# Node tiles summed in order of their chunk counts, with dense work interleaved into the first two aggregations

### What is the reference?

```python
xn = _layernorm(x)                       # block 0
x = x + gnn0(xn) + linear_attention0(xn) # 8 heads of 32, feature map elu + 1
x = x + dense_moe(_layernorm(x))         # 8 experts, all of them, gated by softmax
xn = _layernorm(x)                       # block 1
x = x + gnn1(xn) + attention1(xn)        # messages h_all[edge_type, src] summed by dst
x = x + top2_moe(_layernorm(x))          # 8 experts, the best two

def gnn0(x):                             # twice, with W0, b0 and W1, b1
    neigh = segment_sum(vals[:, None] * x[cols], rows)   # vals: 1 / degree
    return relu(concatenate([x, neigh], 1) @ W.T + b)

def dense_moe(x):
    h = relu(bn(x @ W1[e] + b1)); h = relu(bn(h @ W2[e] + b2))
    return sum_e(w[e] * (h @ Wo[e] + bo[e]))
```

### Which lines change?

The sort now numbers the tiles' chunks in ascending order of the tiles' chunk counts. The first k + 1 tiles of that order then have at most 415(k + 1)/25 chunks, so the chunk after which a tile's sum is done (`DONE`) is a constant. The order itself is data: `PERM` holds the places of the tiles, and engines read them into registers. Loops over chunks are written out. Attention's key/value part and its query part both go beside the first aggregation, at every eighth chunk, with the first dense layer tile by tile; rows of the next table are stored per tile. The second dense layer and the feed-forward (groups of 1, 2, 3, 4, 4, 4, 4, 3 tiles) go beside the second aggregation, in an order that `pace()` lays down when the program is built. The ring has 16 places instead of 32, the one-hots 8 instead of 16; gathers read their indices without a copy; the feed-forward's products with `Wo` take turns in one bank instead of four. The third aggregation uses two banks instead of four. The reload of the scattered slots is issued behind the stores of `hall`, not ahead of them.

```diff
-CH = 32
-HOTS = 16
+RING = 16
+HOTS = 8
+DONE = [NCH * (k + 1) // NT for k in range(NT)]
+MEAN, TURNED, PRODUCTS, ROWS = 0, 2, 4, 6
+END = NCH + 12
+GROUPS = [(0, 1), (1, 2), (3, 3), (6, 4), (10, 4), (14, 4), (18, 4), (22, 3)]
...
+def pace():
+    at, t, c = {}, 0.0, 0
+    for name, weight, need in pieces():
+        while c < END and (c < need or c + 4 <= t):
+            t = max(t, c + 4) + (0.48 if c < NCH else 0.13)
+            c += 1
+        t += weight
+        at[name] = c
+    return at
...
             def gather(layer, table, cols):
-                with pool.Fori(0, TURNS) as i:
-                    for q in range(CH // PART):
-
-                        wait_alone(pool, idx_ready, (i + TURNS * layer) * (CH // PART) + (q + 1))
-                        for s in range(q * PART, (q + 1) * PART):
-                            pool.indirect_dma_start(out=ring[:, s, 0:cols], out_offset=None, in_=table,
-                                                    in_offset=bass.IndirectOffsetOnAxis(ap=idxb[:, s:s + 1], axis=0)
-                                                    ).then_inc(gathered[s], 16)
+                for c in range(NCH):
+                    at = NCH * layer + c
+                    if at >= RING:
+                        pool.wait_ge(summed, at - RING + 1)
+                    pool.indirect_dma_start(out=ring[:, at % RING, 0:cols], out_offset=None, in_=table,
+                                            in_offset=bass.IndirectOffsetOnAxis(ap=IDX[layer // 2][:, c:c + 1], axis=0)
+                                            ).then_inc(gathered[at % RING], 16)
             gather(0, table0[:, :], ROW)
             barrier()
-            barrier()
-            barrier()
             gather(1, table1[:, :], D)
-            barrier(wait=False)
...
+            for k in range(NT):
+                sp.wait_ge(S["gnn_row_ready"], k + READY)
+                sp.dma_start(table1[ds(place[k], P), :], row0[k % 2]).then_inc(row_stored[k % 2], 16)
+                if k + 2 < NT:
+                    own_rows(0, k + 2)
...
-            sp.wait_ge(slot_stored, 16 * EC)
-            sp.dma_start(LOC[1][:, :], slots1.rearrange("(p c) a -> p (c a)", c=SLOTS)).then_inc(slots_loaded, 16)
             hall_v = hall.rearrange("(r n) d -> n r d", n=N)
...
+            sp.wait_ge(slot_stored, 16 * EC)
+            sp.dma_start(LOC[1][:, :], slots1.rearrange("(p c) a -> p (c a)", c=SLOTS)).then_inc(slots_loaded, 16)
...
+            def chunk(layer, c, cols, banks):
+                at = NCH * layer + c
+                pe.wait_ge(hot_ready, at + 1)
+                pe.wait_ge(gathered[at % RING], 16 * (at // RING + 1))
+                if at > 1:
+                    pe.wait_ge(added, at - 1)
+                pe.matmul(bank[banks[at % 2]][:, 0:cols], hot[:, at % HOTS, :], ring[:, at % RING, 0:cols],
+                          start=True, stop=True).then_inc(summed, 1)
...
-            aggregate(0, DS, [0, 1], {1: kv_T, 4: kv_products, 12: kv_sums})
...
-            dense(0)
...
-            aggregate(1, D, [0, 1], {0: q_T, 2: q_products, 7: q_kv, 11: q_outT, 13: q_out})
-            barrier()
-            dense(1)
+            for c in range(END):
+                t, step = divmod(c, 8)
+                if step == 0 and 0 < t <= NT:
+                    kv_sums(t - 1, (t - 1) % 2)
...
+                if c >= QAT:
+                    t, step = divmod(c - QAT, 8)
+                    if step == 0 and t < NT:
+                        q_T(t, t % 2)
...
+                for k in range(NT):
+                    if c == DONE[k] + TURNED:
+                        cat_T(0, k)
+                    if c == DONE[k] + PRODUCTS:
+                        cat_products(0, k)
+                if c < NCH:
+                    chunk(0, c, DS, (0, 1))
...
+            def upto(n):
+                while done[0] < n:
+                    c = done[0]
+                    for k in range(NT):
+                        if c == DONE[k] + TURNED:
+                            cat_T(1, k)
+                        if c == DONE[k] + PRODUCTS:
+                            cat_products(1, k)
+                    if c < NCH:
+                        chunk(1, c, D, (6, 7))
+                    done[0] += 1
...
                 def third(e):
-                    pe.wait_ge(S["ffn_second_relu"], g * 16 + (2 * e + 1 + READY))
-                    pe.wait_ge(S["ffn_expert_added"], g * NE + e + 1)
-                    for j in range(T_):
-                        for k in range(2):
-                            mm = pe.matmul(bank[4 + j // 2][:, (j % 2) * D:(j % 2 + 1) * D], h2[e % 2][:, k, j * P:(j + 1) * P],
-                                           wo[:, e, k, :], start=(k == 0), stop=(k == 1))
-                    mm.then_inc(S["ffn_third_products"], 1)
+                    i = g * NE + e
+                    pe.wait_ge(S["ffn_second_relu"], 2 * i + 2)
+                    for h, js in enumerate(halves(T_)):
+                        upto(AT["third", g, e, h])
+                        bank_free()
+                        for j in js:
+                            for k in range(2):
+                                mm = pe.matmul(bank[4][:, (j % 2) * D:(j % 2 + 1) * D], h2[i % 2][:, k, j * P:(j + 1) * P],
+                                               wo[:, e, k, :], start=(k == 0), stop=(k == 1))
+                        mm.then_inc(S["ffn_bank_filled"], 1)
```

More of the change, by code:

```diff
@@ L66, with halves, pieces, first @@
 ds = bass.ds
+DONE = [NCH * (k + 1) // NT for k in range(NT)]
+MEAN, TURNED, PRODUCTS, ROWS = 0, 2, 4, 6
+END = NCH + 12
+GROUPS = [(0, 1), (1, 2), (3, 3), (6, 4), (10, 4), (14, 4), (18, 4), (22, 3)]
+NG = len(GROUPS)
+def halves(n):
+    return [range(a, min(a + 2, n)) for a in range(0, n, 2)]
+def pieces():
+    for g, (a, n) in enumerate(GROUPS):
+        ready = DONE[a + n - 1] + 12
+        w = 0.76 * n / GT
+        if g == 0:
+            yield ("turn", 0), w, ready
+        yield ("logits", g), 0.4, 0
+        def first(x):
+            for m in range(2):
+                for k in range(2):
+                    yield ("first", g, x, m, k), w, 0
+        def second(x):
+            for m in range(2):
+                for k in range(2):
+                    yield ("second", g, x, m, k), w, 0
+        def third(x):
+            for h, js in enumerate(halves(n)):
+                need = DONE[sum(GROUPS[g + 1]) - 1] + 12 if (x, h) == (NE - 2, 0) and g + 1 < NG else 0
+                yield ("third", g, x, h), 0.76 * len(js) / 2, need
+        yield from first(0)
+        yield from first(1)
+        yield from second(0)
+        yield ("gates", g), 0.3, 0
+        for x in range(2, NE):
+            yield from first(x)
+            yield from second(x - 1)
+            yield from third(x - 2)
+            if x == 4:
+                for h, js in enumerate(halves(n)):
+                    yield ("bias", g, h), 0.2 * len(js), 0
+        yield from second(NE - 1)
+        yield from third(NE - 2)
+        if g + 1 < NG:
+            yield ("turn", g + 1), 0.76, 0
+        yield from third(NE - 1)
+def pace():
[7 more added lines that the diff above has]
+    return at
+AT = pace()
+TURNS = [name for name, _, _ in pieces() if name[0] in ("logits", "gates", "third", "bias")]
+THIRD = [max(u + 1 for u, name in enumerate(TURNS) if name[:3] == ("third", g, x)) for g in range(NG) for x in range(NE)]
 class Steps:
@@ new lines, in own_rows @@
+            def own_rows(layer, k):
+                table, dst = (table0, own) if layer == 0 else (table1, own1)
+                sp.wait_ge(S["gnn_transposed"], NT * layer + k + FREE)
+                sp.dma_start(dst[k % 2], table[ds(place[k], P), 0:D]).then_inc(own_in[k % 2], 16)
+            for e in range(NE):
+                sp.dma_start(w1[:, e, :, :], T["L0_ffn_W1"][e].rearrange("(k p) n -> p k n", p=P)).then_inc(w1_in, 16)
+            own_rows(0, 0)
+            own_rows(0, 1)
+            for k in range(NT):
[3 more added lines that the diff above has]
+                    own_rows(0, k + 2)
@@ L750, in _ @@
             moved(0, [RA[:, 3500 + SLOTS * k:3500 + SLOTS * (k + 1)] for k in range(6)])
-            for q in range(CH // PART):
-                indices(0, 0, q)
+            st.wait()
+            dve.drain().then_inc(idx_ready, 1)
             edge_values()
@@ L771, in _, with onehot @@
             barrier()
-            def onehot(n, i, s):
-                dve.tensor_scalar(hot[:, s % HOTS, :], iota[:, 0:P], LOC[n][:, ds(i * CH + s, 1)], None, ALU.is_equal
+            def onehot(layer, c):
+                at = NCH * layer + c
+                dve.tensor_scalar(hot[:, at % HOTS, :], iota[:, 0:P], LOC[layer // 2][:, c:c + 1], None, ALU.is_equal
                                   ).then_inc(hot_ready, 1)
[L779 to L792, removed]
-                        dve.wait_ge(summed, at + 1)
-                        dve.wait_ge(added, at + PSB)
```

(198 more changed lines are left out.)

560 lines of the change are left out of this document (321 added, 239 removed).

### What does the profiler show before the change?

The page is one execution under the profiler, slowest core; times in us unless marked ns, Lnnn a source line. Parts: engine busy times, 40 slices in busy tenths (PEclk is TensorE's granted clock), DMA queues, the critical chain, the costliest instruction groups (busy, mean ns, idle before and its releaser), DMA issues. The chain is left out here.

```text
span 3345.7 us, 43090 instructions
## 1 busy us (share of the span) xinstructions
PE 2704.4 (81%) x9099; PEld 1524.3 (46%) x9100; DVE 1663.7 (50%) x5292; ACT 702.6 (21%) x1490; POOL 1820.7 (54%) x1774
## 2 busy tenths in 40 slices
PE   0897777777967777779999999899968788876997
PEld 0222343443644444445556655544434344444654
DVE  7998655654266666643212211333345555545332
ACT  1894100000200001012332223333200000021221
POOL 0003777776067777767777777000067777732554
PEclk9998888887989989889999999999977777757999
DMA  4001333334043333352000000122233333364332
GB/s 125 0 0 43 105 106 106 105 106 92 0 126 104 104 103 103 102 126 52 1 1 1 1 1 2 41 88 94 83 89 105 104 105 104 104 158 126 52 52 38
DMA packets 146758, 247.48 MB, mean 74 GB/s; under 512 B 38304, under 2 KB 101403, under 8 KB 146459
## 3 DMA queue, kind: packets, MB, share of 16 engines
q0 software_dynamic: 83456, 178.93, 22.2%
q1 hardware_dynamic: 63259, 68.07, 6.2%
HBM read 200.94 MB, written 46.43 MB: 74 GB/s over the span
## 5 line engine op out<-in xcount | busy, mean ns | idle before, releaser
L1455 PE MATMUL bank<-WA 128*128 128x256 f32 (+1 forms) x2496 | 986.0, 494 | 402.4 <-issue 139.8
L501 POOL DMA_INDIRECT WA<-table,idxb x832 | 800.7, 962 | 656.5 <-DVE idxb L597 406.0
L1455 PEld LDWEIGHTS bank<-WA 128*128 128x128 f32 x2496 | 467.8, 227 | 876.2 <-DVE WA L776 522.0
L501 POOL DMA_INDIRECT WA<-hall,idxb x416 | 396.6, 953 | 479.4 <-DVE idxb L597 352.9
L514 POOL DMA_INDIRECT slots<-LOC,IDX x400 | 471.4, 1178 | 154.4 <-issue 142.2
L798 DVE TENSOR_TENSOR AGG<-AGG,bank 128x258 f32 (+1 forms) x832 | 351.0, 422 | 395.6 <-PE bank L1455 377.4
L776 DVE TENSOR_SCALAR WA<-iota,LOC 128x128 f32<-128x128 f32 x1248 | 366.4, 297 | 0.1
L798 DVE TENSOR_TENSOR X<-X,bank 128x256 f32 x416 | 175.2, 421 | 254.0 <-PE bank L1455 249.5
L924 DVE SCALAR_TENSOR_TENSOR X<-bank,RA,X 128x256 f32 (+1 forms) x200 | 83.5, 478 | 354.7 <-PE bank L1538 354.7
L1246 ACT ACTIVATE RA<-bank,sc 128x512 f32<-128x512 f32 (+1 forms) x224 | 163.7, 732 | 363.3 <-PE bank L1520 238.8
L1346 PE MATMUL bank<-RA 125*128 125x416 f16 x800 | 183.3, 345 | 19.4 <-DVE RA L724 12.5
(11 more groups left out here) (313 smaller groups left out, 2956.6 us busy)
## 6 DMA issues: line engine op xcount, KB each, us to landing
hall<-RA SPq DMA_DIRECT2D x24, 1024.0 KB, 4.4
WA<-table,idxb POOLq DMA_INDIRECT x832, 2.8
WA<-in_L_ffn_W SPq DMA_DIRECT2D x16, 512.0 KB
WA<-hall,idxb POOLq DMA_INDIRECT x416, 2.8
table<-XN SPq DMA_DIRECT2D x2, 3200.0 KB, 13.6
slots<-LOC,IDX POOLq DMA_INDIRECT x400
WA<-in_L_ffn_W SPq DMA_DIRECT2D x16, 256.0 KB
table<-XN SPq DMA_DIRECT2D x1, 3250.0 KB, 11.7
```

The costliest lines, as they stand in the source:

```text
L501: pool.indirect_dma_start(out=ring[:, s, 0:cols], out_offset=None, in_=table, in_offset=bass.IndirectOffsetOnAxis(ap=idxb[:, s:s + 1], axis=0)
L1455: pe.matmul(bank[banks[s % len(banks)]][:, 0:cols], hot[:, s % HOTS, :], ring[:, s, 0:cols], start=True, stop=True).then_inc(summed, 1)
```

### How long did it take before?

| | us |
|---|---|
| median of three runs | 3345.03 |
| lowest, highest | 3343.24, 3345.21 |
| the profiled execution | 3347.41 |
| its span | 3345.7 |
| TensorE busy | 2704.4 (81%) |
| VectorE busy | 1663.7 (50%) |
| ScalarE busy | 702.6 (21%) |
| GpSimd busy | 1820.7 (54%) |

### What happened to the run time?

Run time went down by 9.0%.

The changed kernel takes 3043.31 us (median of four runs, 3042.42 to 3050.11) against 3344.92 us before: a ratio of 0.910, 95% interval 0.909 to 0.911. The predicted 3025 us is 18 us off and the time lies in the range. The profiled executions have spans of 3048.3 and 3345.7 us, a difference of 297.4 us. The profiled one of the changed kernel is the slowest of its four, about 7 us above their median, so differences between traces and between medians can differ by that much.

What follows compares the result with a forecast made beforehand. Gathers bound the first stage (to 868), TensorE the second (809 us plus 60, to 1738); hall products end near 2070, the scatter releases the third aggregation near 2104, 320 us earlier: 3025 us, 8 in 10 between 2950 and 3140.

Steps and rivals of the forecast that it cites:

- gathers keep their pace beside the added work: First stage, with the query half and dense layer beside the gathers: pace kept with some stalls, 570 us, 298 to 868.
- TensorE bounds the second stage at 809 us of work: Second stage: chunk sums 190 us, second dense layer 67 and feed-forward 552 make TensorE the bound at 809 us.
- its 0.46 us per chunk sum: Second stage: TensorE's price for each of 415 chunk sums, 190 us in all.
- 60 us cover the start and the shared bank: Second stage: 60 us added for its start and the third products' single bank; end near 1738.
- the scatter starts near 1468 and ends near 2094: Slot scatter behind layer 1's last gather, 600 us into the second stage: starts at 1468, ends near 2094.
- the 626 us: Slot scatter's duration, 471.4 us busy and 154.4 idle, hidden behind dense and feed-forward work.
- the scatter, no longer the hall products, releases the third aggregation near 2104: Third aggregation waits for the scatter, hall products ending near 2070; it starts near 2104, 320 us earlier.
- The sum: Whole kernel: third aggregation released 320 us earlier, the rest unchanged, giving 3025 us.
- The slower way: Both stages: in-order queues stretch every chunk; beyond 1.80 us per gather slower, at 2.0 us 3515 us; chance 0.04.

### Why was the prediction right, and where it was wrong?

The main cause of the 302 us is that TensorE's dense work moved into the time in which it used to wait for GpSimd's gathers. With the feed-forward alone put back behind the second aggregation the kernel took 3319.3 us instead of 3043.3, 276 us more; with the first dense layer alone put back behind the first aggregation it took 3154.3 us, 111 us more. The two add up to more than the gain, since the interleaved forms are dearer by themselves. The feed-forward alone took 684.6 us in its new form, against 581 us before (1540 to 2121), so 103 us are given back there. Some 70 of them are those of its four groups of four tiles, and there the single bank is the cause: such a group took 88.9 us before, 105.8 to 109.5 us through one bank, and 88.0 us with a second one. The second dense layer was not put back by itself. That its 67 us are hidden too fits the stage with the feed-forward put back: it took 1226 us, about the 1191 us of before less 67 and plus 103.

**That gathers keep their pace beside the added work, so the first stage ends near 868: right.** It ended at 862. The 415 gathers took 536 us, so the rest was not stalls, as forecast, but the 27 us from the last gather to the next layer's first. In the 539 us from 299 to 838 VectorE was busy for 379 and TensorE for 475, so neither became the bound; TensorE's granted clock rose from 0.85 to 0.97 of its 2.4 GHz.

**That TensorE bounds the second stage at 809 us of work: right in kind.** The stage had 415 chunk sums, the second dense layer and the feed-forward. TensorE was busy for 864 of its 953 us, and the gathers took 589 us, from the first to the end of the last, instead of 528, because they waited for room in their ring (99 us in all, for TensorE, of which some 40 us are the 0.30 us that stand between any two of them; 134 waits). With the feed-forward put back behind them they took 530 us. The forecast called its 0.46 us per chunk sum twice the mean of a third products' record; the row's mean is 380 ns, and 0.46 us is twice its busy time over its count (182.5 us over 800). The chunk sums were busy for 252 us, not 190, but rows of different lines overlap (they add up to 982 us where TensorE was busy for 864), so how much of these 62 us lengthened the stage can't be read from them.

**That 60 us cover the start and the shared bank, so the stage ends near 1738: wrong.** It ended at 1815. The stage took 953 us and not 870. Two terms were off. The feed-forward was taken as 552 us, up to 2092 in the trace before; its last group, of one tile, ran until 2121, and those 29 us had been counted into the hall products (332 us, really 295), so in the sum they nearly cancel. The other 54 us are of the size of what the single bank costs: with a second one after the last chunk the hall products started at 1755 instead of 1815. That stage took 893 us, which is the 809 us of work, those 29 us and 55 more, so the 60 us would have covered all the rest, and the bank came on top. The third products wrote half a group, and TensorE then stood until VectorE had taken it, up to 1.6 us each time: 40 us of waits behind the last chunk, and 18 us more of busy time. The forecast had allowed for this in a lump instead of counting the waits, up to two for every expert of every group.

**That the scatter starts near 1468 and ends near 2094: right.** It ran from 1475.9 to 2092.8: 8 us late at its start, and 9 us shorter than the 626 us, which had 12 us of waiting ahead of the first store in them. It kept its price of 1.54 us a store (1.53 before) beside the stores of the hall products.

**That the scatter, no longer the hall products, releases the third aggregation near 2104: wrong.** The hall products were copied out at 2111.3, 19 us behind the scatter's end. What the third aggregation waited for then was the reload of the slots, which the change had put behind the last hall store; it was issued at 2111.75 and used from 2131.37. With the reload ahead of that store the kernel took 3029.6 us, 14 us less. With the second bank, where the hall products ended at 2052, the scatter did come last, and only 37.5 of the 60 us gained arrived at the third aggregation. From the 19.8 us behind the last copy in the first of these kernels and the 17.2 us behind the scatter's end in the second one can estimate the three bounds in the changed kernel: the reload held it to 2144.8, the last hall store would have held it to 2131, and the scatter to 2110. So the scatter came third.

**The sum: right in part by luck.** The third aggregation started at 2144.8, 41 us later than forecast, as much as the hall products' end was late (2111 instead of 2070). The forecast had put it 34 us behind that end, for the scatter; it came 33.5 us behind it, for the reload, and that the two agree is luck. Its start in the kernel before was taken as 2424, the end of the hall products' stretch, and it was 2439.5, which takes 15.5 us off the miss, and 2.7 us were saved behind it. So the spans differ by 297.4 us where 320 were forecast.

**The slower way, queues that wait on each other in every chunk:** it needed 1.80 us per gather over both stages. Measured were 1.29 in the first and 1.42 in the second.

### What carries over to other kernels?

Where one engine paces a stage and another has work that comes after a barrier, look for what the barrier really protects: here a tile's sum is needed, not all sums, and an order of the tiles by size makes the moment of each sum a constant. Then list everything that was hidden behind the work that moved (a scatter, a reload, a store) and give each its new end, since one of them comes last next. A bank that two engines hand to and fro is to be counted as one wait per hand-over, not as an allowance.

### What did the runs show of the hardware?

**The same matmuls show less busy time when TensorE has more to do.** With the feed-forward behind the aggregation, 830 records of chunk sums in the second stage were busy for 337.2 us; with it between them, for 252.3 us. The granted clock of the stretch was 0.80 in the first case and 0.96 in the second; how much of the difference is the clock and how much the overlap with neighbouring matmuls was not separated. Rows of the two kernels, the feed-forward behind first:

```profile
L1697 PE MATMUL bank<-WA 128*128 128x256 f32 x830 | 337.2, 512 | 121.5 <-DVE AGG L902 41.7 <-issue 33.6 <-DMA WA<-table,IDX 27.0
```

```profile
L1697 PE MATMUL bank<-WA 128*128 128x256 f32 x830 | 252.3, 400 | 15.8 <-DVE AGG L902 9.9 <-DVE WA L882 1.8 <-issue 1.2
```

So a TensorE that is busy for 413 of 542 us had more room than the difference of 129 us: with the feed-forward between, the second stage took 273 us less. In the changed kernel the two rows from 861 to 1477 and the 334 us after them hold 864 us of busy time; with the feed-forward behind, the two stretches hold 1015 us for the same products. The Trainium skill says in "Perfetto Trace Analysis", section "Identifying the Most-Contended Engine", that matmul busy time is no good measure of distance to the roofline, because matmuls are pipelined, and proposes the share of peak FLOP/s and the busy share of weight loads. The traces agree as to matmuls: beside the gathers they were busy for 76% of the time with the feed-forward behind (413 of 542 us) and for 93% with it between (559 of 603), while weight loads went from 42% (226.8 us) to 66% (397.2 us).

**A small transfer waits behind one slow store.** The reload of the slots, 208 KB, took 14.36 us to issue and landed after 19.6 us when it stood behind the last hall store, and 14.35 us to issue in the kernel with the feed-forward behind, where the last store of the scatter had started 368 us earlier. On an idle queue it took 0.37 us to issue, and its data was in use 2.4 us after that began; right behind a full hall store of 128 rows, in the kernel with the reload moved, it took 0.41 us to issue. The last hall store, of 53 rows, is what is slow: barriers behind it ended 19.5 us after its issue, in the kernel before and in the one with the reload moved, while the median full store of 128 rows landed after 4.4 to 4.7 us. What SyncE waited for there, in the kernel before and in the one with the reload moved, and the window of that wait in the kernel before:

```profile
SPq L339 <- DMA hall<-RA: 19.1, 1, 19.1
```

```profile
SPq L395 <- DMA hall<-RA: 19.0, 1, 19.0
```

```profile
2419.00:2439.50 20.50, 8.61 (x29) 5.86 (x27) 5.98 (x19) 0.41 (x1) 0.03 (x1) 0.82 0.06 22
```

The 16 DMA engines were busy for 0.06 of that window and moved 22 GB/s, about as much as one of the sixteen alone would make up. The rows do not tell single engines, so that is a guess, and why the store is slow was not tried. The Trainium skill's page "DMA: Bandwidth & Descriptors", section "Queues, rings and completion order", says that each DMA engine consumes the descriptors of a ring in order. The reload's wait behind the slow store fits that, though the traces show no single descriptors.
